# A recommendation tower: table loads in two parts, ids on 128 partitions, and the splits, turned groups and reads placed anew

**Profiler page.** How to read it: one execution, slowest core, us unless ns; L and a number is a source line. 1 busy time by engine, 2 the same in 40 slices (tenths; PEclk the granted TensorE clock), 3 DMA queues, 4 the chain that set the end, 5 groups by cost and what they waited for, 6 DMA issues and landing times.

```text
span 473.4 us, 7786 instructions
## 1 busy us (share of the span) xinstructions
PE 384.8 (81%) x3036; PEld 365.3 (77%) x3036; DVE 202.5 (43%) x432; ACT 168.1 (36%) x296; POOL 307.7 (65%) x284
## 2 busy tenths in 40 slices
PE   0373078998899879996999989987999799969837
PEld 0362078998789878996999888977899799959636
DVE  2282048684345443655156434544365516430120
ACT  1223311454243433343254424343335325431512
POOL 6787774687758785788758776877577876820000
PEclk9986569999899989999999989998999999997969
DMA  4545554638332642256323733364225631240030
GB/s 113 167 156 172 132 119 93 166 95 161 92 71 78 111 111 65 66 103 131 79 65 93 126 81 79 77 109 119 59 66 114 127 76 55 67 83 2 17 46 0
DMA packets 76772, 44.32 MB, mean 94 GB/s; under 512 B 55815, under 2 KB 70589, under 8 KB 76737
## 3 DMA queue, kind: packets, MB, share of 16 engines
q1 hardware_dynamic: 52305, 24.77, 20.0%
q0 software_dynamic: 8832, 18.11, 18.2%
q10 hardware_dynamic: 15600, 0.96, 2.3%
HBM read 37.82 MB, written 5.98 MB: 93 GB/s over the span
## 4 chain that ended last, share of the span: by engine, by line
PE 71%; ACT 8%; SPq 5%; DMA 5%; ACTq 5%; DVE 4%; issue 2%
PE ps_hot L472 25%; PE ps_gram L488 19%; PE ps_mlp L513 12%; PE ps_turn L458 6%; PE ps_mlp L519 6%; ACTq L315 5%; ACT x L542 4%; DMA rows<-in_r_dense_output 4%; SPq L396 3%; ACT x_hi L542 2%; PE ps_mlp L523 2%; DVE x_lo L690 1%; DMA ids_b<-in_ids_t 1%; ACT cells L542 1%; SPq L353 1%
## 5 line engine op out<-in xcount | busy, mean ns | idle before, releaser
L443 POOL DMA_INDIRECT rows<-in_tbl,idx x276 | 306.8, 1111 | 108.9 <-issue 81.1
L670 DVE TENSOR_SCALAR onehot<-ids_b,row_no 125x512 fp32r<-125x512 int32 (+1 forms) x326 | 142.1, 468 | 123.2 <-PE ps_hot L472 104.7
L472 PE MATMUL ps_hot<-onehot,tab_hi 125*128 125x256 f32 x588 | 168.5, 315 | 18.6 <-DVE onehot L670 17.8
L472 PE MATMUL ps_hot<-onehot,tab_lo 125*128 125x256 f32 x588 | 152.6, 288 | 0.0
L472 PEld LDWEIGHTS ps_hot<-onehot,tab_hi 125*128 125x128 f32 x588 | 115.4, 196 | 21.0 <-issue 14.9
L488 PE MATMUL ps_gram<-x 128*108 128x108 f32 x1024 | 114.2, 260 | 13.2 <-ACT cells L542 7.4
L488 PEld LDWEIGHTS ps_gram<-x 128*108 128x108 f32 x1024 | 106.2, 175 | 17.0 <-ACT cells L542 8.8
L472 PEld LDWEIGHTS ps_hot<-onehot,tab_lo 125*128 125x128 f32 x588 | 115.7, 197 | 0.2
L677 DVE COPY cells<-ps_gram 108x432 f32<-108x432 f32 x64 | 38.9, 608 | 103.9 <-PE ps_gram L488 103.9
L458 PE MATMUL ps_turn<-ident,rows 128*128 128x128 f32 x292 | 47.1, 280 | 29.8 <-DMA rows<-in_r_dense_output 19.5
L542 ACT ACTIVATE x<-ps_turn 128x512 f32<-128x512 f32 (+1 forms) x82 | 54.5, 669 | 43.6 <-PE ps_turn L458 43.4
(11 more groups left out here) (40 smaller groups left out, 117.5 us busy)
## 6 DMA issues: line engine op xcount, KB each, us to landing
ids_b<-in_ids_t SPq DMA_DIRECT2D x31, 250.0 KB
gram_scratch<-cells SPq DMA_DIRECT2D x128, 45.6 KB
rows<-in_tbl,idx POOLq DMA_INDIRECT x276, 3.4
pairs<-gram_scratch SPq DMA_DIRECT2D x72, 26.0 KB
x<-in_tbl SPq DMA_DIRECT2D x3, 500.0 KB
rows<-in_r_dense_output SPq DMA_DIRECT2D x16, 64.0 KB, 1.8
ids_b<-in_ids_t SPq DMA_DIRECT2D x8, 125.0 KB
w<-in_tbl SPq DMA_DIRECT2D x2, 500.0 KB
```

What stands on the lines that cost most here:

```text
L443: pool.indirect_dma_start(rows[:, t % 2, row_slot[f], :], None, tables[f - 1], bass.IndirectOffsetOnAxis(ap=idx[:, t, f - 1:f], axis=0)).t ...
L472: last = nc.tensor.matmul(ps_hot[unit % 2][:, j, :], tab[0:VP, s, :], onehot[0:VP, n % OH_BUFS, j, :], start=(s == 0 and part == 0 and j = ...
L670: nc.vector.tensor_scalar(onehot[0:VP, n % OH_BUFS, 0:many, :], ids_b[0:VP, unit % IDS_BUFS, 0:many, :], row_no[UNIT_STEPS[u]][0:VP, s:s + ...
```

**Old kernel.**

| what | value |
|---|---|
| time, median of 3 runs | 472.42 us (470.51 to 474.37) |
| profiled execution, its own time | 475.33 us |
| its span | 473.4 us |
| TensorE matmul busy | 384.8 us (81%) |
| VectorE busy | 202.5 us (43%) |
| ScalarE busy | 168.1 us (36%) |
| GpSimd busy | 307.7 us (65%) |
| TensorE busy, first 62 us | 17.2 us |
| TensorE busy, 172 to 224 us | 47.3 us of 52 |
| mean granted clock | 0.928 |

**Reference program.**

```python
# B = 2048 examples, 26 tables of width 128 (1,000, 1,250, 12,500 or 125,000 rows)
e = jnp.stack([tbl_0[ids[:, 0]], ..., tbl_25[ids[:, 25]]], axis=1)
combined = jnp.concatenate([dense_output[:, None, :], e], axis=1)     # 2048 x 27 x 128
interactions = jnp.einsum('bfd,bgd->bfg', combined, combined)
iu, ju = jnp.triu_indices(27, k=1)                                    # 351 pairs
z = jnp.concatenate([dense_output, interactions[:, iu, ju]], axis=1)
h = jnp.concatenate([z, r_dense_output], axis=1)                      # 607 wide
h = jnp.maximum(h @ W_top1 + b_top1, 0.0)                             # 512
h = jnp.maximum(h @ W_top2 + b_top2, 0.0)                             # 256
y = h @ W_top3
```

**Change tried.** Table loads are issued as partitions 0 to 111 and 112 to 124; ids are broadcast to 128 partitions instead of 125. The start's loads are reordered, and the last layer's weights and the biases are loaded behind the second layer's weights. The dense part of a chunk is split in the tile ahead, under its own semaphores; the first layer's first slice waits for that alone. Nine hot steps instead of two stand between the split and the first layer, and twelve instead of eight are kept for that stretch. In the first tile of each chunk but the first, VectorE copies the second and fourth turned group. ScalarE's six reads of pairs are issued two at a time between Gram banks.

```diff
+VP_MOST = 112
...
-    EARLY = UNIT_STEPS[0]
+    EARLY, MORE = UNIT_STEPS[0], 12
+
+    def fetches(c):
+        return [("fetch", c, k) for k in range(KP)]
...
-        more = [] if last else hot_items(c + 1, EARLY, EARLY + 8)
+        more = [] if last else hot_items(c + 1, EARLY, EARLY + MORE)
...
-            plan += spread(turns(2 * c), hot_items(c, -LATE_STEPS))
-            plan += [("fetch", c - 1)] + early[:2] + spread(grams(2 * c), early[2:-2]) + early[-2:]
-            plan += [("split", c - 1)] + more[:2]
-            plan += spread(mlp(c - 1, 1), more[2:4]) + more[4:6] + mlp(c - 1, 2) + more[6:] + mlp(c - 1, 3)
-
-        fill = [] if last else hot_items(c + 1, EARLY + 8, -LATE_STEPS)
+            plan += spread(turns(2 * c)[:-1], hot_items(c, -LATE_STEPS)) + turns(2 * c)[-1:]
+            plan += early[:4] + spread(grams(2 * c), fetches(c - 1) + early[4:-2]) + early[-2:]
+            plan += [("split", c - 1)] + more[:9]
+            plan += mlp(c - 1, 1) + more[9:11] + mlp(c - 1, 2) + more[11:] + mlp(c - 1, 3)
+
+        fill = [] if last else hot_items(c + 1, EARLY + MORE, -LATE_STEPS)
...
-    plan += [("fetch", CHUNKS - 1)] + [("last_split", k) for k in slices]
+        plan += [] if last else [("dense_split", c)]
+    plan += fetches(CHUNKS - 1) + [("last_split", k) for k in slices]
...
+        def turned_by_dve(t, q):
+
+            return t % TILES == 0 and t > 0 and q in (1, 3)
...
-                sp.dma_start(ids_b[0:VP, n % IDS_BUFS, 0:many, :],
-                             ids_t[UNITS[u][0]:UNITS[u][-1] + 1:step, c * CHUNK:(c + 1) * CHUNK].partition_broadcast(VP)).then_inc(
+                sp.dma_start(ids_b[:, n % IDS_BUFS, 0:many, :],
+                             ids_t[UNITS[u][0]:UNITS[u][-1] + 1:step, c * CHUNK:(c + 1) * CHUNK].partition_broadcast(P)).then_inc(
...
-                sp.dma_start(table_view(stage_of[t], t),
-                             tables[t].rearrange("(p c) d -> p c d", p=VP)).then_inc(table_up[n], 16)
+                of = tables[t].rearrange("(p c) d -> p (c d)", p=VP)
+                for part in (slice(0, VP_MOST), slice(VP_MOST, VP)):
+                    sp.dma_start(stage_of[t][part, :], of[part, :]).then_inc(table_up[n], 16)
...
+            load_ids(1)
             load_dense(0)
-            load_ids(1)
-            sp.dma_start(idx[:, 1:4, :], of_tile[:, 1:4, :]).then_inc(idx_in[1], 16)
             load_table(3)
             load_table(4)
+            sp.dma_start(idx[:, 1:4, :], of_tile[:, 1:4, :]).then_inc(idx_in[1], 16)
...
-                sp.dma_start(w3[:], W3.rearrange("(k p) o -> p (k o)", p=P)).then_inc(w_up, 16)
-                sp.dma_start(bias1[:], b1.rearrange("(m p) -> p m", p=P)).then_inc(w_up, 16)
-                sp.dma_start(bias2[:], b2.rearrange("(m p) -> p m", p=P)).then_inc(w_up, 16)
...
                     sp.dma_start(w2[:], W2.rearrange("(k p) n -> p k n", p=P)).then_inc(w_up, 16)
...
+                        sp.dma_start(w3[:], W3.rearrange("(k p) o -> p (k o)", p=P)).then_inc(w_up, 16)
+                        sp.dma_start(bias1[:], b1.rearrange("(m p) -> p m", p=P)).then_inc(w_up, 16)
+                        sp.dma_start(bias2[:], b2.rearrange("(m p) -> p m", p=P)).then_inc(w_up, 16)
...
             def split_input(c):
                 if c:
                     act.wait_ge(mlp_ready, MLP_GROUPS * (c - 1) + M1)
-                for tl in range(TILES):
-                    copy(dense_to(x_hi, tl), dense_of(TILES * c + tl))
                 act.wait_ge(pairs_up, 16 * len(lines) * (c + 1))
                 copy(x_hi[0:KR, 0:KP, :], pairs[0:KR, :, :]).then_inc(x_hi_ready, 1)
+
+            def split_dense(c):
+                if c:
+                    act.wait_ge(mlp_ready, MLP_GROUPS * (c - 1) + M1)
+                for tl in range(TILES):
+                    last = copy(dense_to(x_hi, tl), dense_of(TILES * c + tl))
+                last.then_inc(dense_hi_ready, 1)
...
                 elif kind == "fetch":
-                    read_pairs(nc.scalar, what[0], act_lines)
+                    read_pairs(nc.scalar, what[0], [line for line in act_lines if line[0] == what[1]])
...
+            def take_turned(t, q):
+                dve.wait_ge(turn_ready, turns_to(t, q + 1))
+                nc.vector.tensor_copy(turned_to(t, q), turned_from(t, q)).then_inc(turn_out_v, 1)
```

More of the change, by code:

```diff
@@ L113, in build @@
     hot_number = {h: n for n, h in enumerate(hot_steps)}
+    turn_list = [(t, q) for t in range(NT) for q in range(len(groups_of(t)))]
     unit_list = [(c, u) for c in range(CHUNKS) for u in range(len(units_of(c)))]
@@ L256, in build @@
         turn_out = sem("turn_out")
+        turn_out_v = sem("turn_out_v")
         hot_ready = sem("hot_ready")
@@ L266, in build @@
         x_hi_ready = sem("x_hi_ready")
+        dense_hi_ready = sem("dense_hi_ready")
+        dense_ready = sem("dense_ready")
         x_ready = sem("x_ready")
@@ L295, in turned_from, with turns_by_dve @@
             return of.rearrange("d (r n) b -> d b r n", n=run)
+        def turned_by_dve(t, q):
+            return t % TILES == 0 and t > 0 and q in (1, 3)
+        def turns_by_dve(t, q=0):
+            return sum(turned_by_dve(n, g) for n in range(t + 1) for g in range(len(groups_of(n)) if n < t else q))
         def looked_up_to(c, u, tiles):
@@ L394, in _ @@
             sp.dma_start(idx[:, 4:NT, :], of_tile[:, 4:NT, :]).then_inc(idx_in[2], 16)
-            with nc.allow_non_contiguous_dma(reason="a few columns of biases and of the last layer"):
-                sp.dma_start(w3[:], W3.rearrange("(k p) o -> p (k o)", p=P)).then_inc(w_up, 16)
-                sp.dma_start(bias1[:], b1.rearrange("(m p) -> p m", p=P)).then_inc(w_up, 16)
-                sp.dma_start(bias2[:], b2.rearrange("(m p) -> p m", p=P)).then_inc(w_up, 16)
             for kind, *what in plan:
@@ L417, in _ @@
                     sp.dma_start(w2[:], W2.rearrange("(k p) n -> p k n", p=P)).then_inc(w_up, 16)
+                    with nc.allow_non_contiguous_dma(reason="a few columns of biases and of the last layer"):
+                        sp.dma_start(w3[:], W3.rearrange("(k p) o -> p (k o)", p=P)).then_inc(w_up, 16)
+                        sp.dma_start(bias1[:], b1.rearrange("(m p) -> p m", p=P)).then_inc(w_up, 16)
+                        sp.dma_start(bias2[:], b2.rearrange("(m p) -> p m", p=P)).then_inc(w_up, 16)
                 if kind == "gram" and what[1] % (GBANKS // 2) == GBANKS // 2 - 1:
@@ L448, in _, with wait_turned @@
         def _(pe):
+            def wait_turned(t, q):
+                by_dve = turns_by_dve(t, q + 1)
+                if turned_by_dve(t, q):
+                    pe.wait_ge(turn_out_v, by_dve)
+                else:
+                    pe.wait_ge(turn_out, turns_to(t, q + 1) - by_dve)
             def turn_group(t, q):
@@ L455, in turn_group @@
                 if n >= 2:
-                    pe.wait_ge(turn_out, n - 1)
+                    wait_turned(*turn_list[n - 2])
                 for j, f in enumerate(features):
@@ L479, in gram_bank @@
                 if kb == 0:
-                    pe.wait_ge(turn_out, turns_to(t + 1))
+                    pe.wait_ge(turn_out, turns_to(t + 1) - turns_by_dve(t + 1))
+                    if t > 1:
+                        pe.wait_ge(turn_out_v, turns_by_dve(t + 1))
                     pe.wait_ge(look_out, units_to(t // TILES + 1))
@@ L502, in mlp_product @@
                     else:
-                        pe.wait_ge(turn_out, turns_to(NT))
+                        pe.wait_ge(turn_out, turns_to(NT) - turns_by_dve(NT))
                 if layer == 1:
[L505 to L508, removed]
+                    if m == 0 and k == KD:
+                        pe.wait_ge(dense_ready, c + 1)
                         if c == 0:
                             pe.wait_ge(w1_ready, KP + 1)
+                    elif m == 0 and (k == 0 or last_chunk):
+                        pe.wait_ge(x_ready, c + 1 + k)
                     r = slice_rows(k)
@@ L545, in high_part @@
                 t = hot[n]
-                act.wait_ge(table_up[n], 16)
+                act.wait_ge(table_up[n], 32)
                 copy(tab_hi[t][0:VP, :, :], table_view(stage_of[t], t)).then_inc(hi_ready, 1)
@@ L551, in take_turned @@
                 if q == 0 and t >= SLOTS and t % TILES == 1:
-                    act.wait_ge(x_ready, t // TILES)
+                    act.wait_ge(dense_ready, t // TILES)
                 copy(turned_to(t, q), turned_from(t, q)).then_inc(turn_out, 1)
@@ L601, in split_slice @@
                 if k == KD:
-                    act.wait_ge(mlp_ready, MLP_GROUPS * (c - 1) + M1)
-                    for tl in range(TILES):
-                        last = copy(dense_to(x_hi, tl), dense_of(TILES * c + tl))
+                    split_dense(c)
+                    return
                 else:
@@ L631, in _ @@
                             high_part(n)
-                if kind == "turn":
```

(23 more changed lines are left out.)

**Predicted.** The prediction took the start and the split before each later chunk's first layer to bound the kernel. Savings of 18, 18 and 2 us sum to 38, less 4 for GpSimd's limit: 438 us, range 424 to 456.

**After the run.** The kernel now needs 5.6% less time.

The kernel after takes 446.73 us (441.28 to 451.15 over four runs) where the kernel before, beside it, takes 471.47 us (467.79 to 474.37): a ratio of 0.944, interval 0.932 to 0.956. It is 24.7 us faster. The ratio is over the fast runs alone, and the 451.15 us run is not among them. The profiled execution took 447.77 us, with a span of 446.0 us.

A forecast was written before the change was run, and what follows sets the result against it.

The forecast's parts named there:

- the first cause: At the start, the tables' queue fills 29.5% of 16 engines' time, as if 125-partition transfers kept only five engines busy.
- The second term: Split before the first layer, each later chunk: closing six of seven waits saves 14 us plus 10 of clock, counted as 18.
- the Gram's waits: TensorE's Gram waits of 7.4 us: spreading ScalarE's reads can take some of them, counted as 2 us.
- The 18 us forecast for the start: First 62 us: tables and ids land sooner, saving 18 us, about half of two TensorE waits of 33.5 us.
- moving the small weights: At the start: moving the small weight loads back helps too, with no size of its own.
- The limit by GpSimd: Gathers end at 391 us at the earliest, some 30 us follow: floor about 421 us, 4 us taken off the gain.

**Why the prediction was nearly right, and where it was mis-sized.**

The forecast was 438 us, 424 to 456; the time is 446.73 us. The direction and the first cause were right. The second term, the split before the first layer, failed: its waits moved instead of closing, and the Gram's waits, counted small, gave what was gained there.

**The main cause is the number of DMA engines that the table loads use.** With the loads in parts of 112 and 13 partitions and ids on 128 as the only change, the kernel took 454.09 us against 474.02, 20 of the 25 us. With both taken out of the changed kernel it took 471.38 us, which is no gain (0.997, interval 0.993 to 1.002). The start is measured here to the Gram of the third tile, the first point behind which both kernels have nearly the same work. With the ids alone taken back, the start stayed as short: that Gram starts at 87.7 us, against 89.7 with the whole change and 108.2 before it, so the tables are what shortened the start. The reading that named it was the share of the tables' queue, close to 5 of 16 engines; in the first 36 us it went from 28.0% to 76.6%, and the bytes moved from 3.73 to 6.32 MB. The trace's packet records show it directly: before, the tables' packets were under way five at a time for 28.9 of 44.0 us, and with the whole change ten or more at a time for 18.2 of 29.0 us. The bytes grew less than the share because each packet took longer, 246 ns instead of 159 for 4,096 bytes (medians). The Trainium skill's page "DMA: Bandwidth & Descriptors", section "Why a DMA increments its semaphore by 16 and not by 1", states that a transfer runs on the largest number of engines, up to 16, that divides the slowest dimension of both of its access patterns. By that rule, 125 partitions go to 5 engines, and 112 or 128 to 16; the trace agrees with five packets at a time and a share of 28.0%, near 5 of 16.

**The 18 us forecast for the start**, about half of a wait of 19.5 us for the first rows and one of 14.0 us for a one-hot, were 18.5 us in the traces. That it comes so near is partly luck, since the half was not worked out. In the first 66 us TensorE's wait for the first rows fell from 19.5 to 14.1 us, its waits for one-hots from 16.5 to 2.1 us and those for ScalarE's copies ahead of the turned groups from 8.8 us to none, while 6.7 us of waits for gathered rows came in. That moving the small weights would help had no size in the forecast: with the loads whole but the weights moved and the order changed, the third tile's Gram came 1.0 us earlier.

**The second term failed at the split.** The forecast counted 18 us for closing six waits ahead of the first layer and the slow clock behind them, 2 us for the Gram's waits, and took 4 us off for GpSimd: 16 us. From the third tile's Gram to the end the traces give 8.9 us, and not from the split. Its step was "with nine hot steps put between split and product, six of seven waits should close" (a hot step is one table lookup as a product with a one-hot). Those six closed: 16.7 us became 4.7 us, all of it at the last chunk. But VectorE makes the one-hots of those very steps, in order behind its half of the split, and the split waits for the pairs: 12.0 us of waits for one-hots stood there instead, so that 16.7 us stayed 16.7 us. The clock went the same way. The first layer's 48 matmuls came down from 7.47 to 5.76 us in four of the first six chunks, as forecast, but the hot steps behind the new waits took 0.41 us a matmul instead of 0.28, and TensorE's busy time over the stretch is 324.6 us after and 325.2 us before.

**What was gained there are the Gram's waits.** Counted at 2 us, they fell by 9.2 us: those for ScalarE from 7.4 to 1.0 us, and 2.8 us at the Gram's start went altogether. They went as well with tables and ids whole again (0.9 us left), and stayed with the parts and the ids as the only change (6.4 and 2.8 us). No run changed the spread reads, the earlier split of the dense part or VectorE's two turned groups alone, so which of them did it stays open.

**The limit by GpSimd was seen but set too low, and in one place only.** The forecast let the last gather end at 391 us with 30 us behind it, a floor of 421 us, and took 4 us off. With the whole change the last gather starts at 394.0 us of a span of 446.0, and GpSimd had waited 0.6 us for TensorE until then: 52 us stand behind it. With the split put behind five of the hot steps it starts at 402.8 us of 444.1, and 41 us stand behind it. The limit also binds earlier. At the start TensorE waits up to 3.9 us for gathered rows, and with 56 of 276 gathers left out the third tile's Gram came 6.1 us sooner. In each chunk 34 gathers of 1.12 us with 0.30 us between them take 48.3 us, beside a chunk of about 49.5 us. That is why putting the split behind five of the hot steps gave nothing (446.11 us): from 107 to 420 us, 11.0 us of waits for one-hots became 12.2 us of waits for rows, and GpSimd's gathers took 61.3% of the chain that ended last. With the 56 gathers left out as well, both were gone, chunks took 46.1 us, and the kernel 420.73 us; with the gathers alone left out it took 441.58 us. So the missing gain of the split is held by two limits at almost the same pace, each of which hides the other.

**The ids on 128 partitions** were counted only at the start. With the ids alone taken back the kernel took 453.52 us against 446.73; the intervals of the two ratios overlap (0.947 to 0.961 and 0.932 to 0.956), so the 6.8 us are likely but not settled. The trace puts the loss behind the start: ScalarE waits 13.4 instead of 6.4 us for the pairs. Why the pairs land later there is open. An ids load is hardly shorter: behind 100 us its packets take 3.7 us on 128 partitions and 3.9 us on 125 (medians for two rows of ids), though more of them are under way at once, 6.8 instead of 3.5 on average.

**What to carry to other kernels.**

Read a queue's share of the engines' time against the partition count of its transfers: a share that stands near a small fraction of the engines while the consumers wait can be a matter of the split, and cutting each load into two with a better count won 20 us here, where the new order and the moved small loads won 1 us. Before work is put into a gap, ask which engine feeds that work, and whether it stands in the same queue of instructions as the thing waited for. When taking away a named wait moves no time, look which wait took its place, and take both away in one run before the first is called harmless. And before a gain is put down to the wait that was aimed at, add up all waits of the stretch: here the gain came from another.

**What the runs showed of the hardware that was not expected.**

The forecast knew that a wait costs clock as well as its length; that this price came whole with the moved waits, and with some of them not at all, was not expected. With the whole change, a chunk with a wait of 1.7 us for a one-hot took 48.1 us at a granted clock of 1.00, and one with a wait of 2.6 us took 50.5 us at 0.97: 2.4 us more for 0.9 us of waiting. In the trace the matmuls ran at the upper level, 2.4 GHz (granted clock 1.00, 0.28 us each), before the wait of 2.65 us, and for 3.7 us after it at the lower, 1.2 GHz (0.41 us each; granted clock 0.55 over those 3.7 us, both edges included). Behind a wait of 1.9 us in the chunk ahead the granted clock was 0.50 as well, from 200.10 to 203.00 us. The Trainium skill's page "TensorE: Matmul & The Clock Gate", section "What's actually happening", names these two levels, the lower for an idle array. This trace agrees on the levels, with granted clocks of 1.00 and 0.50.

Filling the DMA engines did not hold up GpSimd, but it did hold up its transfers. In the first 36 us, where the tables' queue filled 76.6% of the engines' time instead of 28.0%, GpSimd's 25 gathers were busy for 25.9 us, against 26.0 before, while the median gather took 7.8 us from issue to landing, against 4.2. With the parts and the ids as the only change it took 8.1 us, and with both taken back 4.0 us.
